# Rounding, scaling up and squaring weights one whole piece of 2048 columns per instruction instead of four blocks of 512

## The edit

A piece is scaled up, masked, added and subtracted by one instruction each over 4 x 512 columns, and its squares are summed by one instruction (for k and v two parts of 1024, one on ScalarE and one on VectorE). The buffer of scaled blocks holds two pieces (8 blocks) in place of 6 blocks, the buffer of sums one piece in place of two blocks. On VectorE each of the three steps now waits for the one ahead of it, and nothing is interleaved. The lists of steps count pieces and place them anew. They are lists by step: ROUND_KV by the eight key and value tiles, ROUND_GU by the twelve gate and up blocks, ROUND_Q by the four query tiles.

```diff
@@ -45,14 +45,14 @@
 PIECE = {key: n for n, key in enumerate(PIECES)}
 QUANT = [key for key in PIECES if key[0] in "gud"]
 NK = 3
-NMAGIC = 6
+NMAGIC = 2
 NRAW = 3
 
 
 
-ROUND_KV = [0, 2, 0, 2, 2, 2, 2, 2]
-ROUND_GU = [2, 2, 2, 2, 2, 2, 2, 0, 2, 0, 0, 0]
-ROUND_Q = [2, 2, 2, 2]
+ROUND_KV = [0, 1, 0, 1, 0, 0, 1, 0]
+ROUND_GU = [1, 0, 1, 0, 1, 0, 0, 1, 0, 0, 0, 0]
+ROUND_Q = [1, 0, 1, 0]
 SCALE_LEAD = 2
 
 
...
@@ -90,9 +90,9 @@
     return (j // 2) * len(RING_B[0]) + PLACE_B[j // 2][(kind, j % 2, n)]
 
 
-def quant_at(key, k):
-
-    return QUANT.index(key) * KC + k
+def quant_at(key):
+
+    return QUANT.index(key)
 
 
 def build(nc, x, w_in_t, b_qc, b_k, b_v, w_out_t, b_out, gate_w, up_w, down_w, gate_s, up_s, down_s,
...
@@ -166,9 +166,9 @@
         fuse = gate_work[:, 2:4, :]
         qtmp = gate_work[:, 0:3, :]
 
-        yy = sb("yy", [P, 3, D])
-        magic = yy.rearrange("p a e -> p (a e)").bitcast(BF16).rearrange("p (a e) -> p a e", e=D)
-        msum = sb("msum", [P, 2, D])
+        yy = sb("yy", [P, 4, D])
+        magic = yy.rearrange("p a e -> p (a e)").bitcast(BF16).rearrange("p (n k e) -> p n k e", n=NMAGIC, k=KC)
+        msum = sb("msum", [P, KC, D])
 
         ident = sb("ident", [P, P], F16)
         ones = sb("ones", [P, 1])
...
@@ -270,11 +270,10 @@
 
 
         SPLIT_SQUARES = [("k", 0), ("v", 0)]
-        BY_SCALAR = [(key, k) for key in SUMMED for k in range(KC) if k < 2 or key not in SPLIT_SQUARES]
 
         def scalar_squares(key):
 
-            return sum(SUMMED.index(piece) <= SUMMED.index(key) for piece, _ in BY_SCALAR)
+            return SUMMED.index(key) + 1
 
         def squares_place(key):
 
...
@@ -312,7 +311,7 @@
         def wait_converted(eng, key):
 
             if key in QUANT:
-                eng.wait_ge(rounded, quant_at(key, KC - 1) + 1)
+                eng.wait_ge(rounded, quant_at(key) + 1)
             else:
                 eng.wait_ge(w_lo_ready, KC * (split_of(key)[2] + 1))
 
...
@@ -584,22 +583,20 @@
             def sum_squares(key):
 
                 wait_raw(act, key)
-                for k in range(2 if key in SPLIT_SQUARES else KC):
-                    nc.scalar.activation(squares_place(key)[:, k, :], raw_of(key)[:, k, :], ACT.Square,
-                                         accum_out=ssq[:, PIECE[key], k:k + 1]).then_inc(squares_ready, 1)
+                n = 2 if key in SPLIT_SQUARES else KC
+                nc.scalar.activation(squares_place(key)[:, 0:n, :], raw_of(key)[:, 0:n, :], ACT.Square,
+                                     accum_out=ssq[:, PIECE[key], 0:1]).then_inc(squares_ready, 1)
 
             def scale_up(n0, n1):
 
-
                 for n in range(n0, n1):
-                    key, k = QUANT[n // KC], n % KC
-                    if k == 0:
-                        if key[0] in "gu":
-                            sum_squares(key)
-                        wait_raw(act, key)
+                    key = QUANT[n]
+                    if key[0] in "gu":
+                        sum_squares(key)
+                    wait_raw(act, key)
                     if n >= NMAGIC:
                         act.wait_ge(rounded, n - NMAGIC + 1)
-                    nc.scalar.activation(magic[:, n % NMAGIC, :], raw_of(key)[:, k, :], ACT.Copy, scale=MAGIC_UP)\
+                    nc.scalar.activation(magic[:, n % NMAGIC, :, :], raw_of(key)[:, :, :], ACT.Copy, scale=MAGIC_UP)\
                         .then_inc(scaled_up, 1)
 
             def weight_high(key, k0=0, k1=KC):
...
@@ -613,7 +610,7 @@
 
             def scale_down(n):
 
-                act.wait_ge(rounded, KC * (QUANT.index(("d", n)) + 1))
+                act.wait_ge(rounded, quant_at(("d", n)) + 1)
                 nc.scalar.activation(wd[:, n * KC:(n + 1) * KC, :], wd[:, n * KC:(n + 1) * KC, :], ACT.Copy,
                                      scale=inv[:, SC[f"f{n}"]:SC[f"f{n}"] + 1]).then_inc(wd_ready, 1)
 
...
@@ -783,18 +780,17 @@
             def sum_squares(key):
 
                 wait_raw(dve, key)
-                for k in range(2, KC):
-                    w = raw_of(key)[:, k, :]
-                    n = done(dve.scalar_tensor_tensor(squares_place(key)[:, k, :], w, 1.0, w, ALU.mult, ALU.mult,
-                                                      accum_out=ssq[:, PIECE[key], k:k + 1]))
-                dve.wait_ge(dve_done, n)
+                w = raw_of(key)[:, 2:KC, :]
+                then(dve.scalar_tensor_tensor(squares_place(key)[:, 2:KC, :], w, 1.0, w, ALU.mult, ALU.mult,
+                                              accum_out=ssq[:, PIECE[key], 1:2]))
 
             def add_squares(name):
 
                 pieces = NORMS[ORD[name]][1]
                 c, n = PIECE[pieces[0]], len(pieces)
                 dve.wait_ge(squares_ready, scalar_squares(pieces[-1]))
-                dve.tensor_reduce(ssqp[:, c:c + n], ssq[:, c:c + n, :], AX_X, ALU.add).then_inc(ssqp_ready, 1)
+                parts = 2 if pieces[0] in SPLIT_SQUARES else 1
+                dve.tensor_reduce(ssqp[:, c:c + n], ssq[:, c:c + n, 0:parts], AX_X, ALU.add).then_inc(ssqp_ready, 1)
 
             def power_of(ap):
 
...
@@ -844,39 +840,29 @@
                 dve.tensor_scalar(nus[:, n * IPP:(n + 1) * IPP], us[:, n * IPP:(n + 1) * IPP],
                                   scl[:, c:c + 1], -1.0, ALU.mult, ALU.mult).then_inc(scale_ready, 1)
 
-            def quantised(key, k):
+            def quantised(key):
                 kind, n = key
                 if kind == "d":
-                    return wd[:, n * KC + k, :]
-                return (wg if kind == "g" else wu)[:, k, n * D:(n + 1) * D]
+                    return wd[:, n * KC:(n + 1) * KC, :]
+                return (wg if kind == "g" else wu)[:, :, n * D:(n + 1) * D]
 
             def quantise(n0, n1):
 
-
-                for pair in range(n0, n1, 2):
-                    blocks = range(pair, min(pair + 2, n1))
-                    made, summed = {}, {}
-                    for n in blocks:
-                        m = magic[:, n % NMAGIC, :].bitcast(U16)
-                        dve.wait_ge(scaled_up, n + 1)
-                        made[n] = done(dve.tensor_scalar(m, m, EXPONENT_16, HALF_BIT_16, ALU.bitwise_and,
-                                                         ALU.bitwise_or))
-                    for n in blocks:
-                        key = QUANT[n // KC]
-                        wait_raw(dve, key)
-                        dve.wait_ge(dve_done, made[n])
-                        if n >= 2:
-                            dve.wait_ge(rounded, n - 1)
-                        summed[n] = done(dve.scalar_tensor_tensor(
-                            msum[:, n % 2, :], magic[:, n % NMAGIC, :], MAGIC_MIN, raw_of(key)[:, n % KC, :],
-                            ALU.max, ALU.add))
-                    for n in blocks:
-                        key = QUANT[n // KC]
-                        if key[0] in "gu":
-                            dve.wait_ge(squares_ready, scalar_squares(key))
-                        dve.wait_ge(dve_done, summed[n])
-                        dve.scalar_tensor_tensor(quantised(key, n % KC), magic[:, n % NMAGIC, :], MAGIC_MIN,
-                                                 msum[:, n % 2, :], ALU.max, ALU.subtract).then_inc(rounded, 1)
+                for n in range(n0, n1):
+                    key = QUANT[n]
+                    m = magic[:, n % NMAGIC, :, :]
+                    bits = m.bitcast(U16)
+                    dve.wait_ge(scaled_up, n + 1)
+                    then(dve.tensor_scalar(bits, bits, EXPONENT_16, HALF_BIT_16, ALU.bitwise_and, ALU.bitwise_or))
+                    wait_raw(dve, key)
+                    if n:
+                        dve.wait_ge(rounded, n)
+                    then(dve.scalar_tensor_tensor(msum[:, :, :], m, MAGIC_MIN, raw_of(key)[:, :, :],
+                                                  ALU.max, ALU.add))
+                    if key[0] in "gu":
+                        dve.wait_ge(squares_ready, scalar_squares(key))
+                    dve.scalar_tensor_tensor(quantised(key), m, MAGIC_MIN, msum[:, :, :], ALU.max, ALU.subtract)\
+                        .then_inc(rounded, 1)
 
             def take_k(t):
                 j = t // TPC
...
@@ -1149,7 +1135,7 @@
                                                 ("u", wu, lambda: fill_b("up", j, i), b_full)):
                         dst = fill()
                         if j == 0 and i % IPP == 0:
-                            pe.wait_ge(rounded, quant_at((kind, i // IPP), KC - 1) + 1)
+                            pe.wait_ge(rounded, quant_at((kind, i // IPP)) + 1)
                         terms = []
                         for k in range(KC):
                             wk = w[:, k, i * P:(i + 1) * P]
```

## The computation

```python
def quantized_matmul(x, w, scale):
    wq = w.astype(jnp.float8_e4m3fn).astype(x.dtype)
    return jnp.einsum('bsi,io->bso', x, wq) * scale

xn = layernorm(x)                                   # [2, 1024, 512]
Q, K, V = jnp.split(xn @ W_in.T + b_in, 3, axis=-1)
Q, K = rope(Q, 256), rope(K, 256)
A = jnp.sum(K / norm(K) * V, axis=-2)
s = (A[:, None, :] * Q) @ W_out.T + b_out + xn
gate = silu(quantized_matmul(xn, gate_w, gate_scale))   # gate_w, up_w: [512, 1536]
up = quantized_matmul(xn, up_w, up_scale)
g = silu(quantized_matmul(gate * up, down_w, down_scale))
out = x + s * g
```

## Where the time went without the edit

| what | value |
|---|---|
| measured time, median of 3 | 563.59 us |
| span of the profiled execution, first to last instruction | 560.3 us |
| TensorE matmul busy | 442.6 us (79%) |
| VectorE busy | 268.1 us (48%) |
| GpSimd busy | 211.6 us (38%) |
| ScalarE busy | 196.3 us (35%) |
| mean granted TensorE clock | 0.926 |
| TensorE idle before gate products, first 200 us | 47.7 us in 5 waits, longest 21.8 |

### Its profile

One profiled execution on the slowest core, in us unless ns is written; L12 is line 12 of the kernel. 1 busy time (PEld: TensorE's weight loads), 2 busy tenths in 40 slices (PEclk: granted clock), 3 DMA queues, 4 the chain that ended last, 5 costly groups with the idle time before them and its releaser, 6 DMA issues.

```text
span 560.3 us, 5818 instructions
## 1 busy us (share of the span) xinstructions
PE 442.6 (79%) x2056; PEld 200.9 (36%) x2064; DVE 268.1 (48%) x442; ACT 196.3 (35%) x371; POOL 211.6 (38%) x296
## 2 busy tenths in 40 slices
PE   1046947850857069929999999999999999999996
PEld 1012423320313024404454444444444444444442
DVE  6026739915864199165633314364444044343316
ACT  4135515530723067160464510133621140333510
POOL 5003549905130156016420724763138633000710
PEclk9996979985778579969999999999999999999999
DMA  9342002220412042005100005000000003100001
GB/s 314 117 168 77 1 0 76 75 75 1 163 63 75 0 121 106 1 19 168 39 0 2 16 5 187 20 1 0 1 1 2 0 1 112 39 1 1 0 1 75
DMA packets 15388, 29.74 MB, mean 53 GB/s; under 512 B 1536, under 2 KB 1536, under 8 KB 15360
## 3 DMA queue, kind: packets, MB, share of 16 engines
q1 hardware_dynamic: 15360, 29.38, 15.8%
HBM read 25.18 MB, written 4.19 MB: 52 GB/s over the span
## 4 chain that ended last, share of the span: by engine, by line
PE 55%; issue 2%; DVE 2%; POOL 0%; ACT 0%; POOLq 0%; DVEq 0%
PE ring_b L1124 26%; PE ring_a L1124 17%; PE ring_b L1174 6%; PE ring_b L1173 5%; PE turn L1117 1%; DVE kv_or_y L1011 0%; DVE wo_lo L817 0%; DVE wd L878 0%; PE ring_a L1185 0%; DVE yy L1022 0%; ACT kv_or_y L690 0%; ACT wo_hi L611 0%; DVE msum L870 0%; DVE yy L1026 0%; DVE yy L1030 0%
## 5 line engine op out<-in xcount | busy, mean ns | idle before, releaser
L1124 PE MATMUL ring_a<-xt_hi,wg 128*128 128x512 f16 x192 | 76.0, 396 | 47.7 <-ACT gate_work L632 47.7
L1124 PE MATMUL ring_b<-xt_hi,wu 128*128 128x512 f16 x192 | 74.5, 388 | 3.4 <-DVE wu L878 3.4
L1124 PE MATMUL ring_a<-xt_lo,wg 128*128 128x512 f16 x192 | 76.0, 396 | 0.0
L1124 PE MATMUL ring_b<-xt_lo,wu 128*128 128x512 f16 x192 | 74.1, 386 | 0.0
L1174 PE MATMUL ring_b<-wd,fu_lo 128*128 128x512 bf16 x192 | 72.8, 379 | 0.5
L1173 PE MATMUL ring_b<-wd,fu_hi 128*128 128x512 bf16 x184 | 69.7, 379 | 0.0
L1124 PE MATMUL ring_b<-wi_hi,xt_hi 128*128 128x512 f16 x128 | 50.8, 397 | 13.8 <-DVE wi_lo L817 9.6
L632 ACT ACTIVATE gate_work<-ring_a,ngs 128x512 f32<-128x512 f32 x48 | 32.8, 683 | 78.6 <-PE ring_a L1124 78.6
L948 DVE TENSOR_TENSOR fu_lo<-gate_work,fu_hi 128x512 f16<-128x512 f32 x36 | 24.9, 693 | 64.9 <-ACT fu_hi L638 64.9
L1124 PE MATMUL ring_b<-wi_lo,xt_hi 128*128 128x512 f16 x128 | 50.7, 396 | 0.0
L1124 PE MATMUL ring_b<-wi_hi,xt_lo 128*128 128x512 f16 x128 | 50.3, 393 | 0.0
(11 more groups left out here) (115 smaller groups left out, 776.1 us busy)
## 6 DMA issues: line engine op xcount, KB each, us to landing
x_in<-x SPq DMA_DIRECT2D x16, 256.0 KB, 3.1
raw<-x SPq DMA_DIRECT2D x16, 256.0 KB, 2.8
out<-yy SPq DMA_DIRECT2D x16, 256.0 KB, 2.1
raw<-w_in_t SPq DMA_DIRECT2D x3, 1024.0 KB, 7.5
raw<-gate_w SPq DMA_DIRECT2D x3, 1024.0 KB, 5.8
raw<-up_w SPq DMA_DIRECT2D x3, 1024.0 KB, 5.2
raw<-down_w SPq DMA_DIRECT2D x3, 1024.0 KB, 5.3
raw<-w_out_t SPq DMA_DIRECT2D x1, 1024.0 KB, 7.2
```

The source lines that it names most:

```text
L1124: last = pe.matmul(dst, lhs, rhs, start=start and n == 0, stop=stop and n == len(terms) - 1)
```

## Measured

New time over old: 1.0202, so slower.

The changed kernel takes 575.53 us (median of 4 runs, 572.91 to 576.29) against 563.75 us before (563.42 to 564.07): the ratio is 1.0202, with a 95% interval of 1.018 to 1.0225. It is 11.8 us slower, where 1.0 us less had been forecast.

What follows compares the result with a forecast made beforehand. Up to about 240 us a chain of GpSimd reductions, not TensorE, was taken as the bound. Keys and values -2.9 us, gate and up +4.9 us, behind q's scale -3.0 us: -1.0 us, so 562.6 us, range 559.5 to 566.0 us.

Steps and rivals of the forecast that it cites:

- That reductions on GpSimd bound the first part, and VectorE's total counts little: Up to about 240 us: a chain of GpSimd reductions, not TensorE, sets the time; the GpSimd step ahead of each counts.
- Gate and up: Ahead of fused blocks 1 and 5: a whole piece, 5.4 us, replaces half a piece, 2.8 us; +4.9 us in all.
- Keys and values: Up to f0's reduction: rounding leaves tiles 4, 5, 7; two save 1.6 us each, tile 1's delay costs 0.3 us: -2.9 us.
- Behind the scale of the query weights: Rounding at block 8 is gone: low query weights 2 us sooner, GpSimd's rotation meets less VectorE work, 1 us: -3.0 us.
- Each reduction at the same price of some 15 us: GpSimd's reduction chain: each begins when GpSimd has done the step ahead of it, and costs some 15 us.
- The strongest way to the other side: GpSimd's key steps don't speed up, as VectorE's other work fills the slots; only -3.0 and +5.2 remain: 565.8 us.

## Afterwards

### Why the prediction was wrong

The main cause of the 2.0% is where the rounding work now stands: a step on VectorE rounds a whole piece at once, and such steps fall on or just ahead of GpSimd's work and reductions, which set the time of about the first 240 us. With all instructions left at 2048 columns and only the pieces u1 and u2 moved from ahead of fused blocks 1 and 5 to behind them, the changed kernel went from a ratio of 1.0202 to the kernel before to 1.0071. With VectorE's 512-column instructions the same in both, whole-piece steps at the new places gave 1.027, half-piece steps at the old places 1.0091. Neither difference is the exact share of the places in the changed kernel: the first takes away a whole piece where the change had added half a piece, and in the second up to 6.4 us of some 10 are one long wait of GpSimd that the changed kernel doesn't have. From the changed kernel itself, VectorE's old places and 512-column form put back together return 1.1%, some 6 of the 11.8 us, while the 512-column form alone, tried in three ways, returns nothing that the runs show (1.0217 to 1.027).

- **That reductions on GpSimd bound the first part, and VectorE's total counts little: right.** VectorE got 12.1 us less busy, and the kernel 11.8 us slower. Ahead of the reduction for the output weights (o's) GpSimd was 13.5 us later than before, of 13.6 us by which the whole span grew.
- **Gate and up, +2.45 us ahead of each of two reductions: right in kind and size.** A whole piece was to stand there in place of half a piece. From fused block 0 to 1, and from 4 to 5, it took 6.76 us after and 4.44 us before, +2.3 us each. (By its own terms, 5.4 us less 2.8 us, the forecast should have had 2.6 us.) It is the part of the main cause that had been seen.
- **Keys and values, -2.9 us up to f0's reduction: wrong in sign, the step that failed first.** Tiles without rounding were to save 3.2 us and a delay at tile 1 to cost 0.3 us. The last key addition ahead of f0's reduction ended 3.7 us later instead (116.62 us against 112.92). The prediction priced a collision of GpSimd with VectorE at what 512-column instructions had shown; at tile 1 it cost 3.25 us (23.20 us of GpSimd work in place of 19.95). There two GpSimd instructions on one column each took 2.25 and 2.60 us beside two VectorE instructions of 2.29 us, where they had taken 0.73 and 0.88 us. From there to f0's reduction the work took 35.07 us in place of 34.76. The tiles freed of rounding, 4, 5 and 7, did gain 1.7, 1.6 and 1.6 us (an addition took 1.26 us in place of 1.72), one tile more than had been counted; but tiles 3 and 6, where a whole piece now stands in place of half a piece, lost 2.6 us each, and the sum had put that at nothing. The Trainium skill, SBUF — State Buffer, "SBUF: two separate sides", says that of a VectorE instruction with two SBUF inputs and a GpSimd instruction that reads SBUF the one that starts first gets their common port pair "for the whole instruction; the other fully blocks". The trace agrees: each of the two one-column instructions ended within 0.5 us of the end of a VectorE instruction.
- **Behind the scale of the query weights (q's), -3.0 us: wrong.** The low part of these weights was ready 1.4 us sooner, where 2 us had been said (7.9 us behind q's scale against 9.3). GpSimd's query rotation was to meet less VectorE work; it met longer instructions, and took 13.1 us in place of 9.9 us, with single steps of 3.32 and 3.19 us. With the 512-column form at the same places the stretch from q's to o's reduction took 24.5 to 26.0 us in place of 28.6.
- **Each reduction at the same price of some 15 us, so that none had a term in the sum: wrong.** f2's reduction and the idle time behind it took 10.61 us in place of 7.30. The reduction met the rounding of piece d0 on VectorE (1.67 us in place of 0.41), and the idle time behind it the load of piece d2 (8.94 us in place of 6.90). With that load held back it was 6.79 us again, but the load then lengthened the next such stretch from 5.79 to 7.22 us, and the kernel gained nothing that the runs show (1.0208).
- **The strongest way to the other side, 565.8 us** (GpSimd's key steps don't speed up), took the gain in the key tiles away, but no more; that it could turn into a loss, and that the reductions themselves could grow, was missing, and so the range ended at 566.0 us.

Long instructions were my first theory for the whole loss, and they are not it. Back in 512 columns at the new places, the kernel's ratio was 1.0254 in rows of four, 1.027 in pairs and 1.0217 with a stop after each. Long ones do take GpSimd's time at tile 1 and in the rotation: rows of four gave 1.6 and 3.1 us back there. But with twelve short ones without a real stop between them (rows of four and pairs) GpSimd's instruction for fused block 1 took 6.55 us, where it took 1.53 us beside whole-piece instructions, and the work up to f1's reduction grew by 5.5 us. The two effects about cancel. At the old places, where there was no such step, merging each pair of 512 columns into one instruction of 1024 cost 1.2% by itself, about half of it as longer GpSimd work, the other half as idle time of GpSimd behind earlier loads: what a long instruction costs depends on where it stands.

What stays open: with VectorE's places and form put back, and ScalarE's whole-piece instructions and the buffer for two pieces kept, 0.9% (5.2 us) stay. The trace puts 4.7 us of idle time of GpSimd in its way, which began just behind loads of 1 to 2 MB; whether ScalarE's form brings that about, or costs something by itself, wasn't tried alone.

### What to carry to other kernels

A step list that was tuned in small units is part of the kernel: when the unit is doubled, work falls onto other places, and the price is read at the dependent step behind each place, not in the engine's busy time. Where VectorE and GpSimd meet on the critical chain, as here, price a collision by the new instruction's length or by the whole unbroken run of instructions, not by the collisions that the old trace shows. A load that is issued earlier because its buffer came free earlier can lengthen a wait elsewhere; look at what is in flight when a stretch of the critical chain begins.

### What the runs showed that was not expected

GpSimd's idle stretch ahead of a reduction, 5.7 to 5.9 us when quiet, depended on when loads were issued. For f1's, with loads of 2 MB:

| kernel | loads issued from, us | stretch begins, us | stretch, us |
|---|---|---|---|
| before | 144.96 | 143.78 | 5.87 |
| u1 and u2 behind the fused blocks | 146.74 | 144.56 | 5.91 |
| changed | 145.02 | 147.99 | 7.26 |
| old places, pairs merged to 1024 columns | 142.15 | 143.13 | 9.46 |
| changed, VectorE's half-piece steps and form of before | 142.22 | 143.21 | 9.25 |

Loads issued behind its beginning left it alone, those issued 1 us ahead of it cost 3.4 to 3.6 us, and those issued 3 us ahead 1.4 us. With 1 MB it was less: before, the load of piece u2 was issued at 111.81 us, 1.1 us ahead of f0's stretch, which took 7.45 us; in the changed kernel it was issued 6.5 us ahead, and the stretch took 5.79 us. That is a gain of 1.7 us which the prediction didn't have. Only one run moved a load by itself, the one with d2's load held back: the longer wait moved along with it. The Trainium skill, GPSIMD Engine Reference, "Instruction dispatch", says that the first call of a freshly loaded kernel pays a code load of about 6 us with no instruction in the profile; the quiet stretches of 5.87 and 5.91 us agree with that, and the longer ones differ from it, so here it isn't a constant. That the stretches are such a load, no run here shows.

A run of VectorE instructions without a stop keeps GpSimd waiting beyond one instruction: 6.55 us for an instruction of 1.16 us, as twelve of 512 columns went by, in both forms that were issued without a stop after each.
